# Layer 1 attention: TensorE subtracts the head maximum in all four score banks, in three bf16 parts

### What does this kernel compute?

```python
Q = query @ Wq_w.T + Wq_b
K = key @ Wk_w.T + Wk_b
V = value @ Wv_w.T + Wv_b
Qh, Kh, Vh = (split_heads(Q), split_heads(K), split_heads(V))    # 16 heads of 16
energy = jnp.einsum('bhqd,bhkd->bhqk', Qh, Kh) * scale
attn = jax.nn.softmax(energy, axis=1)                            # over the heads
out = jnp.einsum('bhqk,bhkd->bhqd', attn, Vh)
```

### Which lines change?

TensorE subtracts the maximum in all four banks. The product is in bf16: the maximum is taken in three parts, the upper half of its fp32 word, the upper half of the remainder, and the upper half of the remainder of that, each read in place with a stride of two bf16 elements. VectorE computes the two remainders (`R1H`, `R2H`, 100 elements a partition) in place of its two subtractions of 400. Each half of the banks is released to ScalarE after its six products, and both exponentials read PSUM. The scores of the next chunk wait for the exponential of their half of the banks.

```diff
--- before.py
+++ after.py
@@ -153,10 +153,12 @@
 
         BVO = AR[:, A_BC + 2 * D:A_BC + 3 * D].bitcast(BF16)
         ONE3 = OHX[:, 3, :]
-        NEG = ar(A_BC + 3 * D, P)
+        NEG = AR[:, A_BC + 3 * D:A_BC + 3 * D + P // 2].bitcast(BF16)
+        R1H, R2H = WORK[:, 1400:1500], WORK[:, 1500:1600]
         EH = [ar(A_E + 1600 * i, QUAD, QUAD * TQ) for i in range(3)]
         XN = ar(A_XN, NT, D)
         NSC = ar(A_NS, D)
+        HP = [v[:, 0:TQ].bitcast(BF16)[:, 1:2 * TQ:2] for v in (MXH, R1H, R2H)]
         ATV = [AT[:, i, :].rearrange("p (k t) -> p k t", k=KD) for i in range(2)]
 
         def wk(off, n):
@@ -618,10 +620,10 @@
                         o_evac(1, b - 1, 1 - par)
                     if not first:
                         act.wait_ge(sem("pv_done1"), 3 * (b - 1) + ch + 1)
-                    act.wait_ge(sem("neg_done1"), 3 * b + ch + 1)
-                    nc.scalar.activation(EH[ch][0:kn, 2:4, :], PS[0:kn, 2:4, 0:N4], ACT.Exp).then_inc(sem("psum_exp1"), 1)
-                    act.wait_ge(sem("sub_done1"), 6 * b + 2 * ch + 2)
-                    nc.scalar.activation(EH[ch][0:kn, 0:2, :], EH[ch][0:kn, 0:2, :], ACT.Exp).then_inc(sem("exp_done1"), 1)
+                    for i in range(2):
+                        act.wait_ge(sem("neg_done1"), 6 * b + 2 * ch + i + 1)
+                        nc.scalar.activation(EH[ch][0:kn, 2 * i:2 * i + 2, :], PS[0:kn, 2 * i:2 * i + 2, 0:N4],
+                                             ACT.Exp).then_inc(sem("exp_done1"), 1)
                     if ch == 0 and not last:
                         k_evac(1, b + 1, 1 - par, 0)
                         k_evac(1, b + 1, 1 - par, 1)
@@ -1038,7 +1040,7 @@
             def head_sum(b, c):
 
                 kn = KCH[c][1]
-                dve.wait_ge(sem("exp_done1"), 3 * b + c + 1)
+                dve.wait_ge(sem("exp_done1"), 6 * b + 2 * c + 2)
                 e, s8, s4, s2 = EH[c][0:kn], wk(0, 800)[0:kn], wk(800, 400)[0:kn], wk(1200, 200)[0:kn]
                 ch1(nc.vector.tensor_tensor(s8.rearrange("p (a n) -> p a n", a=2), e[:, 0:2], e[:, 2:4], ALU.add))
                 ch1(nc.vector.tensor_tensor(s4, s8[:, 0:400], s8[:, 400:800], ALU.add))
@@ -1065,13 +1067,8 @@
                     nc.vector.tensor_reduce(MXH[0:kn], s4.rearrange("p a h t -> p t a h"), axis=AX.XY,
                                             op=ALU.max).then_inc(sem("hmax_done1"), 1)
                     dve.wait_ge(sem("hmax_done1"), n + 1)
-                    if not first:
-                        dve.wait_ge(sem("pv_done1"), 3 * (b - 1) + c + 1)
-
-                    for bk in range(2):
-                        ins = nc.vector.tensor_tensor(EH[c][0:kn, bk, :].rearrange("p (h t) -> p h t", h=QUAD), s4[:, bk],
-                                                      MXH[0:kn].unsqueeze(1).to_broadcast([kn, QUAD, TQ]), ALU.subtract)
-                        ins.then_inc(sem("sub_done1"), 1)
+                    ch1(nc.vector.tensor_tensor(R1H[0:kn], MXH[0:kn], HP[0][0:kn], ALU.subtract))
+                    nc.vector.tensor_tensor(R2H[0:kn], R1H[0:kn], HP[1][0:kn], ALU.subtract).then_inc(sem("parts_done1"), 1)
                     if c or not first:
                         head_sum(*((b, c - 1) if c else (b - 1, 2)))
                     if c == 2 and not first:
@@ -1079,11 +1076,11 @@
 
             attn1(0, 0, True, False)
             with dve.Fori(0, (NT - 2) // 2) as r:
-                ch1.begin(18 * r + 6)
+                ch1.begin(24 * r + 9)
                 for h in range(2):
                     attn1(2 * r + h + 1, 1 - h, False, False)
-                assert ch1.n == 18
-            ch1.begin(18 * ((NT - 2) // 2) + 6)
+                assert ch1.n == 24
+            ch1.begin(24 * ((NT - 2) // 2) + 9)
             attn1(NT - 1, 1, False, True)
             head_sum(NT - 1, 2)
             wo_add1(NT - 1, 1)
@@ -1470,11 +1467,7 @@
                 for k in range(KD):
                     for bk in range(4):
                         if k == 0 and (c or not first):
-
-                            if bk < 2:
-                                pe.wait_ge(sem("sub_done1"), 2 * n - 1 + bk)
-                            else:
-                                pe.wait_ge(sem("psum_exp1"), n)
+                            pe.wait_ge(sem("exp_done1"), 2 * n - 1 + bk // 2)
                         rows = slice(32 * bk, 32 * bk + 32)
                         ins = mm(PS[0:kn, bk, k * 2 * TQ:(k + 1) * 2 * TQ], KT[par][rows, k, k0:k0 + kn],
                                  QB[par][rows, k].rearrange("p h t -> p (h t)"), start=(k == 0), stop=(k == KD - 1))
@@ -1483,12 +1476,14 @@
             def minus_max1(b, c):
 
                 kn = KCH[c][1]
-                pe.wait_ge(sem("hmax_done1"), 3 * b + c + 1)
-                for bk in (2, 3):
-                    ins = mm(PS[0:kn, bk, 0:N4].rearrange("p (h t) -> p h t", h=QUAD), NEG[0:kn, 0:kn],
-                             MXH[0:kn].unsqueeze(1).to_broadcast([kn, QUAD, TQ]), start=False, stop=True,
-                             skip_group_check=True)
-                ins.then_inc(sem("neg_done1"), 1)
+                pe.wait_ge(sem("parts_done1"), 3 * b + c + 1)
+                for bk in range(4):
+                    for i in range(3):
+                        ins = mm(PS[0:kn, bk, 0:N4].rearrange("p (h t) -> p h t", h=QUAD), NEG[0:kn, 0:kn],
+                                 HP[i][0:kn].unsqueeze(1).to_broadcast([kn, QUAD, TQ]), start=False, stop=(i == 2),
+                                 skip_group_check=True)
+                    if bk % 2:
+                        ins.then_inc(sem("neg_done1"), 1)
 
             def values1(b, par, c):
                 k0, kn = KCH[c]
```

### What does the profiler show before the change?

The page is one execution under the profiler, slowest core; times in us unless marked ns, Lnnn a source line. Parts: engine busy times, 40 slices in busy tenths (PEclk is TensorE's granted clock), DMA queues, the critical chain, the costliest instruction groups (busy, mean ns, idle before and its releaser), DMA issues.

```text
span 1721.4 us, 27079 instructions
## 1 busy us (share of the span) xinstructions
PE 1455.1 (85%) x9110; PEld 894.5 (52%) x9111; DVE 974.3 (57%) x2085; ACT 603.2 (35%) x1477; POOL 464.6 (27%) x338
## 2 busy tenths in 40 slices
PE   5999999999699389999999678899898344999980
PEld 3566666666466345555555345555555232666650
DVE  3566666666865710000000269999999677555546
ACT  2566666666121022222222133333333102343430
POOL 2000000000100111111111115566566405555540
PEclk9899999999899589999999889999999655999995
DMA  8000000000300700000000350000000230222226
GB/s 281 17 18 17 9 17 17 17 9 1 118 10 20 266 25 24 24 21 24 21 24 21 106 183 19 17 17 26 17 17 0 75 113 16 79 79 78 77 68 190
DMA packets 62534, 93.86 MB, mean 55 GB/s; under 512 B 6689, under 2 KB 43497, under 8 KB 62497
## 3 DMA queue, kind: packets, MB, share of 16 engines
q1 hardware_dynamic: 53184, 67.94, 12.3%
q0 software_dynamic: 9312, 25.44, 4.8%
HBM read 75.72 MB, written 17.63 MB: 54 GB/s over the span
## 4 chain that ended last, share of the span: by engine, by line
PE 69%; DVE 14%; issue 7%; ACT 3%; DMA 2%; POOL 2%; SPq 2%; DVEq 0%; ACTq 0%; POOLq 0%
PE PS L1398 7%; PE PS L1410 7%; PE PS L1559 6%; PE PS L1439 6%; PE PS L1250 6%; PE PS L1240 6%; PE PS L1264 5%; PE PS L1190 4%; DVE head_max L1065 3%; PE PS L1340 3%; PE PS L1488 3%; PE PS L1180 3%; DVE work L1043 2%; PE PS L1331 2%; SPq L192 2%
## 5 line engine op out<-in xcount | busy, mean ns | idle before, releaser
L420 POOL TENSOR_TENSOR arena<-arena,head_sum 121x1600 f32<-121x1600 f32 (+1 forms) x48 | 171.4, 3570 | 147.2 <-DVE head_sum L1049 147.2
L770 DVE TENSOR_REDUCE neg_max<-PS 100x2 f32<-100x722 f32 x128 | 116.1, 908 | 130.6 <-PE PS L1240 130.5
L350 POOL DMA_INDIRECT work<-tokens,token_of_row x97 | 94.2, 971 | 271.0 <-PE PS L1385 258.2
L978 DVE TENSOR_TENSOR work<-work,PS 128x512 f32<-128x512 f32 x32 | 22.0, 687 | 234.5 <-PE PS L1410 234.5
L526 ACT ACTIVATE work<-PS,neg_max 100x361 f32<-100x361 f32 x256 | 140.7, 560 | 2.0 <-DVE neg_max L770 2.0
L341 POOL TENSOR_TENSOR arena<-arena,consts 128x200 f32<-128x200 f32 x64 | 45.9, 737 | 342.1 <-PE PS L1240 335.3
L357 POOL DMA_INDIRECT pairs_y<-work,pair_of_row x97 | 95.8, 987 | 143.9 <-ACT work L579 143.0
L1398 PE MATMUL PS<-arena,work 128*128 x516 | 130.5, 385 | 0.0
L1250 PEld LDWEIGHTS PS<-consts,work 100*121 100x121 f32 x768 | 92.5, 187 | 69.4 <-issue 49.8
L508 ACT ACTIVATE arena<-PS 121x600 f32<-121x600 f32 x128 | 85.9, 671 | 121.0 <-PE PS L1250 121.0
L1559 PE MATMUL PS<-arena,work 128*128 x260 | 124.0, 599 | 0.0
(11 more groups left out here) (203 smaller groups left out, 2522.1 us busy)
## 6 DMA issues: line engine op xcount, KB each, us to landing
arena<-in_L_ffn_w SPq DMA_DIRECT2D x40, 512.0 KB, 8.9
arena<-in_ctx_t SPq DMA_DIRECT2D x32, 361.0 KB, 3.0
arena<-in_L_ffn_wg SPq DMA_DIRECT2D x8, 1024.0 KB, 8.3
arena<-pairs_y SPq DMA_DIRECT2D x8, 800.0 KB
arena<-in_L_ffn_w SPq DMA_DIRECT2D x16, 256.0 KB, 9.1
tokens<-arena SPq DMA_DIRECT2D x8, 400.0 KB
work<-pairs_y SPq DMA_DIRECT2D x16, 200.0 KB
arena<-in_L_xattn_w SPq DMA_DIRECT2D x2, 1024.0 KB, 11.7
```

Of the source, the lines that this page charges most:

```text
L420: nc.gpsimd.tensor_tensor(e, e, r.to_broadcast([kn, H, TQ]), ALU.mult).then_inc(sem("p_done1"), 1)
```

### How long did it take before?

| | |
|---|---|
| median of 3 runs | 1726.26 us (1724.44 to 1729.05) |
| profiled execution, its own time | 1723.64 us |
| span of the profiled execution | 1721.4 us |
| TensorE busy (PE) | 1455.1 us, 85% |
| VectorE busy (DVE) | 974.3 us, 57% |
| ScalarE busy (ACT) | 603.2 us, 35% |
| GpSimd busy (POOL) | 464.6 us, 27% |
| chain that ended last, by engine | PE 69%, DVE 14%, issue 7%, ACT 3% |
| first and last head maximum of layer 1 attention | start at 1025.9 and 1343.8 us |

### Faster or slower?

Slower: a run takes 1.2% more time than it did.

The changed kernel takes 1747.02 us (median of 4 runs, 1746.22 to 1747.82), the kernel before 1725.35 us (4 runs): ratio 1.0123, 95% interval 1.0105 to 1.0141. The change costs 21.7 us. The profiled execution of the changed kernel has a span of 1745.9 us against 1721.4 us.

A forecast was written before the change was run, and what follows sets the result against it. The prediction took TensorE's in-order ring in layer 1 attention as the bound: 0.65 us growth less 0.25 us relief, net 0.4 us in 48 chunks, 19 us, taken as 18 us: 1744 us, range 1728 to 1760.

The forecast's parts named there:

- The longer block on TensorE: TensorE's subtraction in layer 1 attention: 1.36 us becomes 2.04 us, so its ring grows by 0.65 us a chunk.
- The slack that hides a part of it: Layer 1 attention: VectorE's relief gives back at most the 0.25 us a chunk for which TensorE waited for the maximum.
- a little off for the last tile: Last tile of layer 1 attention, without projections and VectorE's: lowers the 19 us loss a little, to 18 us.
- The relief of VectorE: VectorE, layer 1 attention: two 0.57 us subtractions go, two 0.26 us operations come, a gain of about 0.6 us a chunk.
- The rival: VectorE at 96% is the true limit, TensorE's idle 10% absorbs the block: 29 us off, 1697 us; faster: chance 0.13.

### Why the prediction came out where it did, and which step failed

The prediction was 1744 us, in 1728 to 1760; the time is 1747.0 us. It reached a loss of 18 us through TensorE alone. Of the measured loss of 21.7 us, 19.4 us come without TensorE's longer block, by a path that the prediction booked as a gain, so the nearness of the total is luck in good part.

**The main cause** is the place of the two new remainders on VectorE, where GpSimd's multiply holds them up. A chunk's pace is set by the longer of two rings that run side by side, and the change lengthened both. The longer one, before and after, is GpSimd's and VectorE's: GpSimd multiplies for 3.58 us, and a VectorE operation with both inputs in SBUF that starts meanwhile stands until the multiply ends; the head sum behind it releases the next multiply. The remainders stand in that ring, and it went from 20.44 to 21.83 us a tile of three chunks, in twelve tiles of the middle. The other is TensorE's: subtraction, exponential, scores, values, projections. Seen alone, with GpSimd's multiply shortened, it went from 19.13 to 21.40 us, beyond the old pace and just below the new one. With the twelve passes cut to four and the remainders kept, the kernel took 1744.6 us, ratio 1.0123, and 21.88 us a tile: nearly the whole loss without the long block. With the remainders left out and the twelve passes kept, 1736.9 us, ratio 1.0073; with both cut, 1720.4 us. Each ring by itself yields 19.4 and 11.7 us of loss, which is why the two don't add up, and taking away one gives back only 2.4 or 10.2 us.

**The longer block on TensorE: right in mechanism, a little small in size.** Four fp32 records of 1.36 us in all become twelve bf16 products; I put them at 2.04 us, they took 2.14 us, so the ring grew by 0.78 us. The prediction wrote 0.65 us, where its own terms give 0.68 us (2.04 - 1.36). With GpSimd's multiply cut to 4 of 100 queries in both kernels, so that only this ring is left, the change costs 7.09 - 6.34 = 0.75 us a chunk, and 32 us in all (1698.3 to 1730.3).

**The slack that hides a part of it: right in kind, too small.** The prediction let VectorE give back 0.25 us a chunk, read from TensorE's waits for the maximum (7.9 us in 28 chunks, which is 0.28 us). Before, TensorE's own ring was 6.34 us in a pace of 6.76 us, so there were 0.42 us. The pace of 6.76 us is 317.9 / 47; the prediction said about 6.7. Without the remainders the change cost 0.27 us a chunk (7.03 - 6.76), against 0.4 us predicted: the slack was missed by more than the block. The prediction also took a little off for the last tile; outside the twelve middle tiles the changed kernel in fact lost more, 8.2 of the stage's 24.8 us in 11 of the 47 distances, and this part was not taken apart.

**The relief of VectorE: this step failed.** The prediction booked two subtractions of 0.57 us against two remainders of 0.26 us as a gain of 0.6 us. Busy time did fall, from 96.16 to 83.78 us in 100, but the ring of VectorE with GpSimd became longer. The subtractions read PSUM and were not held by GpSimd; the remainders read only SBUF, and the first took 0.63 us in the mean where its size takes 0.26 us. Worse, they stand in the order ahead of the head sum. Before, the operation held was the head sum's first addition, which ended 0.86 us after the multiply; now the hold falls on the remainder, and the second remainder and all of the head sum follow it. The ring from multiply to multiply went from 6.6 us to 7.1 us (7.63 us where a tile's residual sum stands in it), beyond the pace of before. With the short block and the full multiply the first remainder took 1.51 us in the mean; with the multiply shortened it took 0.26 us, and the kernel fell from 1744.6 us to 1685.3 us. On top of the long block the remainders cost 12.3 us of stage (330.4 to 342.7), which the prediction lacked; its 0.4 us a chunk for TensorE's part, 19 us against 12.5 us measured (330.4 - 317.9), made up for half of it.

**The rival** of the prediction, that VectorE at 96% is the true limit and its relief makes the kernel faster (1697 us), had a true half: VectorE's side did set the pace before, but by its ring with GpSimd and not by its busy time, and 24.7 us come off when GpSimd's multiply is shortened in that kernel (1722.9 to 1698.3), 19.7 us of them between the first and the last head maximum. Its other half was wrong, as the ring was not shortened but lengthened. Even the relief alone buys little: with neither VectorE's two subtractions nor the remainders, and a short block, the kernel is 4.7 us faster than before, as the addition of the head sum then arrives earlier and stands for longer (up to 2.70 us). VectorE's 96% was partly standing: the head sum's first addition was recorded at 1.79 us for 0.98 us of work.

Two limits remain. The shortened multiply takes away both the hold and the multiply's own length from its ring, and these two can't be parted by these runs. That the hold acts is seen in the single operations (0.26 us or up to 1.99 us for the same remainder, and in the changed kernel it ended 0.11 to 0.13 us after the multiply in all 43 chunks in which it started beside one). And no run put the remainders behind the head sum: what their place in the order costs is read from the timelines and not tested.

### What carries over to other kernels?

Before moving work between engines, list the rings that close on themselves from chunk to chunk and their lengths; the pace is the longest, and a saving in busy time says nothing of it. Look at where an operation's inputs lie: in these runs, beside a GpSimd multiply that reads SBUF, a VectorE subtraction with one PSUM input ran free and one with two SBUF inputs stood until GpSimd was done, so 100 elements cost up to 2 us. Where one line's mean is far above the same shape elsewhere, suspect that its busy time is waiting, and look for an instruction of another engine that ends just ahead of it each time. The chain of waits doesn't show such a hold as a wait: in the changed kernel it runs mostly over TensorE, and the hold is only the length of one remainder.

### What did the runs show of the hardware that was not expected?

GpSimd's hold on VectorE: the same 100-element subtraction took 0.26, 0.76, 1.17 and 1.99 us, by how much of the 3.58 us multiply was left; the 800-element addition took 0.98 us free and up to 2.70 us held. The multiply itself stayed at 3.56 to 3.59 us in the rows read. GpSimd's smaller product, on 128x200 elements, took 1.00 us in the mean before and 0.54 us in the changed kernel (1100 to 1300 us); whether VectorE's additions hold it up in turn was not tested. A bf16 moving operand read with a stride of two elements out of fp32 words streamed 400 columns in 0.178 us, so three bf16 parts in place of one fp32 product took 0.54 us against 0.68 us a bank. The longer block comes from doing four banks and not two. A bf16 product of 256 columns without such a stride took 0.11 us in the chain of waits, which would be an estimated 0.17 us for 400 columns: the stride costs little.
